# Mask addition moved from TensorE to VectorE's head maxima in two attention layers, with the third retention layer's update regrouped

## The edit

In the two masked layers the score product no longer has a mask product ahead of it. VectorE's one reduction per group is replaced by four instructions, one per head of 128x128: each adds the mask to the scores, negates, writes the result back to the bank and puts the minimum of it into the head's column of the negated maxima. The mask product ahead of the shifted scores stays. In the third retention layer the gate (tanh of g_xattn[3]) goes into the decayed sums as they are copied out of PSUM; (x - mean) * decayed is formed before the inverse root is there, and the root enters in the multiply-add that updates x; statistics and roots go by halves of four blocks, and so do those of the norm behind it.

```diff
...
+                if q.u.layer.mask:
+                    mask = causal_b[:, 0, :] if q.u.layer is MLA else mask_b[:, q.b, :]
+                    for j in range(QUAD):
+                        h = QUAD * g + j
+                        head = SCORE[g % 2][:, j * P:(j + 1) * P]
+                        m = dve.tensor_tensor_reduce(head, head, mask, -1.0, 3.0e38, ALU.add, ALU.min, neg_max[:, q.e, h:h + 1])
+                    m.then_inc(max_done, 1)
+                    return
                 dve.tensor_reduce(neg_max[:, q.e, QUAD * g:QUAD * (g + 1)], SCORE[g % 2][:, :].rearrange("p (h k) -> p h k", h=QUAD),
                                   AX_X, ALU.max, negate=True).then_inc(max_done, 1)
...
-                dst, mask = SCORE[g % 2], q.u.layer.mask
-                if mask:
-                    masked(q, dst, 0)
-                pe.matmul(dst[:, :], q_st[:, q.e, g, :], k_blk[:, q.e, g, :], start=not mask, stop=True, skip_group_check=True).then_inc(s_ready, 1)
+                pe.matmul(SCORE[g % 2][:, :], q_st[:, q.e, g, :], k_blk[:, q.e, g, :], start=True, stop=True).then_inc(s_ready, 1)
...
-                    act.activation(decayed[:, 4 * th:4 * th + 4, :], bank[2 + th][:, :].rearrange("p (b k) -> p b k", k=P), ACT.Copy).then_inc(set_act, 1)
+                    act.activation(decayed[:, 4 * th:4 * th + 4, :], bank[2 + th][:, :].rearrange("p (b k) -> p b k", k=P), ACT.Copy,
+                                   scale=tgs[:, 3:4]).then_inc(set_act, 1)
...
-            inverse_root(F2.m0, NB)
-            inverse_root(L3.m0, NB)
-            inverse_root(F3.m0, NB)
+            inverse_root(F2.m0, 0, NB)
+            for blk in (L3, F3):
+                for th in range(NH):
+                    inverse_root(blk.m0 + th, 4 * th, 4)
...
-                if blk is L3:
-
-                    for th in range(NH):
-                        cut = slice(4 * th, 4 * th + 4)
-                        dve.wait_ge(xn_ready, blk.a0 + th + 1)
-                        dve.tensor_tensor(sq[:, cut, :], xn[:, cut, :], decayed[:, cut, :], ALU.mult).then_inc(l3_mul, 1)
-                    for th in range(NH):
-                        cut = slice(4 * th, 4 * th + 4)
-                        dve.wait_ge(l3_mul, th + 1)
-                        dve.scalar_tensor_tensor(x[:, cut, :], sq[:, cut, :], tgs[:, 3:4], x[:, cut, :], ALU.mult, ALU.add).then_inc(l3_done, 1)
+
+            def last_moments(th, ready):
+
+                cut = slice(4 * th, 4 * th + 4)
+                dve.wait_ge(*ready)
+                for b in range(4 * th, 4 * th + 4):
+                    m = dve.bn_stats(st6[:, b, :], x[:, b, :])
+                link(m)
+                for b in range(4 * th, 4 * th + 4):
+                    m = dve.bn_aggr(mv[:, b, :], st6[:, b, :])
+                link(m)
+                dve.tensor_scalar(ve[:, cut], mv[:, cut, 1], EPS, None, ALU.add).then_inc(moments_ready, 1)
+
+            def decay_products(th):
+
+                for b in range(4 * th, 4 * th + 4):
+                    m = dve.scalar_tensor_tensor(sq[:, b, :], x[:, b, :], mv[:, b, 0:1], decayed[:, b, :], ALU.subtract, ALU.mult)
+                m.then_inc(l3_mul, 1)
+
+            def add_decayed(th):
+
+                dve.wait_ge(l3_mul, th + 1)
+                dve.wait_ge(rstd_ready, L3.m0 + th + 1)
+                for b in range(4 * th, 4 * th + 4):
+                    m = dve.scalar_tensor_tensor(x[:, b, :], sq[:, b, :], rstd[:, b:b + 1], x[:, b, :], ALU.mult, ALU.add)
+                m.then_inc(l3_done, 1)
+
+            def last_rows(th):
+
+                dve.wait_ge(rstd_ready, F3.m0 + th + 1)
+                for b in range(4 * th, 4 * th + 4):
+                    m = dve.tensor_scalar(x_row[:, b, :], x[:, b, :], mv[:, b, 0:1], rstd[:, b:b + 1], ALU.subtract, ALU.mult)
+                m.then_inc(xn_ready, 1)
+
+            def last_norms():
+
+                for th in range(NH):
+                    last_moments(th, (ffn_done, 7))
+                for th in range(NH):
+                    decay_products(th)
+                for th in range(NH):
+                    add_decayed(th)
+                    last_moments(th, (l3_done, th + 1))
+                for th in range(NH):
+                    last_rows(th)
...
-            normed_inputs(L3)
-            normed_inputs(F3)
+            last_norms()
```

More of the change, by code:

```diff
@@ L135 @@
 F2 = Ffn("f2", 20, 20, 19, 17, 24, 4)
-L3 = Ffn("l3x", 22, None, 20, 18, None, None)
-F3 = Ffn("f3", 24, 22, 21, 19, None, 4)
+L3 = Ffn("l3x", None, None, 20, 18, None, None)
+F3 = Ffn("f3", 22, 22, 22, 20, None, 4)
 PARTS0 = NH * E0
@@ L484, in _, with inverse_root @@
         def _(pool):
-            def inverse_root(m, n):
+            def inverse_root(m, first, n):
+                cut = slice(first, first + n)
                 pool.wait_ge(moments_ready, m + 1)
-                pool.tensor_tensor(rstd[:, 0:n], ve[:, 0:n], neg_half[:, 0:n], ALU.pow).then_inc(rstd_ready, 1)
+                pool.tensor_tensor(rstd[:, cut], ve[:, cut], neg_half[:, cut], ALU.pow).then_inc(rstd_ready, 1)
             pool.memset(neg_half[:, :], -0.5).then_inc(set_pool, 1)
@@ L593, in _ @@
             attention(SECOND, -1)
-            inverse_root(F1.m0, NB)
+            inverse_root(F1.m0, 0, NB)
             def gather(blk, j):
@@ L758, in stack_queries, with masked @@
                 stack(0, part).then_inc(queries_ps, 1)
[L760 to L768, removed]
+            def masked(q, dst):
+                mask = causal_b[:, 1:2, :] if q.u.layer is MLA else mask_t[:, q.b:q.b + 1, :]
+                pe.matmul(dst[:, :].rearrange("p (g k) -> p g k", g=NG), ident_b[:, :], mask.broadcast_to([P, NG, P]), start=True, stop=False, skip_group_check=True)
             def scores(q, g):
@@ L798, in shifted @@
                 if mask:
-                    masked(q, dst, 1)
+                    masked(q, dst)
                 pe.matmul(dst[:, :], k_st[:, q.u.k % 2, q.e, g, :], q_blk[:, q.e, g, :], start=not mask, stop=False, skip_group_check=True)
@@ L1641, in normed_inputs @@
             def normed_inputs(blk):
-                if blk is L3:
[L1644 to L1648, removed]
+                ready = [(resid_done, blk.r0 + b + 1) for b in range(NB)]
                 variance([(ready[b], x[:, b, :]) for b in range(NB)])
@@ L1652, in normed_inputs @@
                 dve.wait_ge(rstd_ready, blk.m0 + 1)
+                rows = x_row if blk is F1 else xn
                 for b in range(NB):
[L1654 to L1657, removed]
+                    m = dve.tensor_scalar(rows[:, b, :], x[:, b, :], mv[:, b, 0:1], rstd[:, b:b + 1], ALU.subtract, ALU.mult)
```

## What the kernel has to compute

```python
def _layernorm(x, axis=-1, eps=1e-05):
    m = jnp.mean(x, axis=axis, keepdims=True)
    v = jnp.var(x, axis=axis, keepdims=True)
    return (x - m) / jnp.sqrt(v + eps)

# mla, 16 heads of 8
scores = jnp.einsum('bqhd,bkhd->bhqk', qq, kk) * scale
scores = jnp.where(causal[None, None], scores, jnp.finfo(scores.dtype).min)
probs = jax.nn.softmax(scores, axis=-1)
...
# _L2_xattn_ref, 16 heads of 8
scores = jnp.einsum('bhqd,bhkd->bhqk', q, k) / math.sqrt(DK)
scores = jnp.where(mask[:, None, :, :] == 0, jnp.float32(-1000000000.0), scores)
p = jax.nn.softmax(scores, axis=-1)
...
# _L3_xattn_ref: r_t = 0.9 r_(t-1) + k_t v_t
return q * jnp.swapaxes(rs, 0, 1)
...
x = x + jnp.tanh(g_xattn[3]) * _L3_xattn_ref(_layernorm(x, axis=-1), ctx_1024, ctx_1024)
x = x + jnp.tanh(g_ffn[3]) * _L3_ffn_ref(_layernorm(x, axis=-1), ...)
```

## Where the time went without the edit

| | before |
|---|---|
| median of 3 runs | 658.6 us (656.32 to 662.84) |
| profiled execution, its own time | 661.38 us |
| its span in the profile | 659.6 us |
| TensorE matmul, busy | 524.0 us (79%) |
| VectorE, busy | 359.6 us (55%) |
| ScalarE, busy | 254.8 us (39%) |
| GpSimd, busy | 164.5 us (25%) |

### One profiled run, no edit

How to read it: one execution, slowest core, us unless ns; L and a number is a source line. 1 busy time by engine, 2 the same in 40 slices (tenths; PEclk the granted TensorE clock), 3 DMA queues, 4 the chain that set the end, 5 groups by cost and what they waited for, 6 DMA issues and landing times. The chain is left out here.

```text
span 659.6 us, 12624 instructions
## 1 busy us (share of the span) xinstructions
PE 524.0 (79%) x4432; PEld 375.7 (57%) x4432; DVE 359.6 (55%) x1041; ACT 254.8 (39%) x514; POOL 164.5 (25%) x202
## 2 busy tenths in 40 slices
PE   3898999998899899979984688389995713399991
PEld 2566666665666555746643577156653213299991
DVE  4556686766455378776655211356554174466532
ACT  2255665545345632346551132135553501122331
POOL 3104261526221010010000474200000000355641
PEclk9999999989899999999995599679998575599996
DMA  8334222122122000123302476122220002499963
GB/s 239 69 84 110 61 53 67 43 56 61 30 55 62 6 1 0 27 67 77 74 17 64 156 237 200 41 52 61 58 58 1 0 0 65 150 329 306 301 189 107
DMA packets 69377, 59.91 MB, mean 91 GB/s; under 512 B 8674, under 2 KB 59620, under 8 KB 69316
## 3 DMA queue, kind: packets, MB, share of 16 engines
q1 hardware_dynamic: 65124, 52.93, 28.6%
q0 software_dynamic: 2432, 4.99, 2.8%
q10 hardware_dynamic: 1760, 1.19, 0.6%
HBM read 35.62 MB, written 4.59 MB: 61 GB/s over the span
## 5 line engine op out<-in xcount | busy, mean ns | idle before, releaser
L1260 ACT ACTIVATE probs<-bank 128x512 f32<-128x512 f32 x160 | 95.5, 597 | 104.4 <-PE bank L802 103.2
L1518 DVE TENSOR_REDUCE neg_max<-bank 128x4 f32<-128x512 f32 x160 | 107.3, 687 | 24.2 <-PE bank L783 22.5
L783 PE MATMUL bank<-k_blk,q_st 128*128 128x512 f32 x160 | 86.1, 543 | 5.8 <-issue 2.6
L800 PE MATMUL bank<-q_blk,k_st 128*128 128x512 f32 x160 | 81.8, 511 | 0.8 <-DVE max_t L1524 0.6
L802 PE MATMUL bank<-max_t,selm 128*128 128x128 bf16 x640 | 65.1, 225 | 0.0
L812 PE MATMUL bank<-probs,v_pad 128*32 128x128 f32 x1280 | 59.4, 282 | 4.3 <-ACT probs L1260 4.2
L802 PEld LDWEIGHTS bank<-max_t,selm 128*128 128x128 bf16 x640 | 37.2, 100 | 38.5 <-issue 37.6
L736 PE MATMUL bank<-qk_hi,sel 128*128 128x256 f32 x144 | 43.6, 326 | 12.8 <-POOL qk_lo L521 4.9
L601 POOL DMA_INDIRECT x_slot<-table,gather_of x38 | 36.8, 969 | 54.1 <-issue 30.0
L812 PEld LDWEIGHTS bank<-probs,v_pad 128*32 128x32 f32 x1280 | 27.6, 108 | 28.6 <-ACT probs L1260 14.6
L535 POOL COPY v_pad<-v_st 128x128 f32<-128x128 f32 x32 | 11.4, 357 | 127.6 <-PE bank L812 116.4
(11 more groups left out here) (322 smaller groups left out, 1063.9 us busy)
## 6 DMA issues: line engine op xcount, KB each, us to landing
q_blk<-q_st SPq DMA_DIRECT2D x160, 64.0 KB, 2.1
k_blk<-k_st SPq DMA_DIRECT2D x128, 64.0 KB, 2.0
w_all<-in_w SPq DMA_DIRECT2D x16, 512.0 KB, 4.5
hid<-in_w SPq DMA_DIRECT2D x15, 512.0 KB, 5.0
w_all<-in_w SPq DMA_DIRECT2D x8, 256.0 KB
hid<-in_w SPq DMA_DIRECT2D x8, 256.0 KB, 4.5
ctx_t<-in_w SPq DMA_DIRECT2D x4, 512.0 KB
table<-x_row SPq DMA_DIRECT2D x6, 256.0 KB, 2.6
```

Of the source, the lines that this page charges most:

```text
L783: pe.matmul(dst[:, :], q_st[:, q.e, g, :], k_blk[:, q.e, g, :], start=not mask, stop=True, skip_group_check=True).then_inc(s_ready, 1)
L800: pe.matmul(dst[:, :], k_st[:, q.u.k % 2, q.e, g, :], q_blk[:, q.e, g, :], start=not mask, stop=False, skip_group_check=True)
L1260: act.activation(probs[:, g, :], SHIFT[g % 2][:, :], ACT.Exp, scale=q.u.layer.scale).then_inc(exp_done, 1)
L1518: dve.tensor_reduce(neg_max[:, q.e, QUAD * g:QUAD * (g + 1)], SCORE[g % 2][:, :].rearrange("p (h k) -> p h k", h=QUAD), AX_X, ALU.max, neg ...
```

## A guess before measuring

It took TensorE as busiest in both masked layers, with VectorE paying for its relief, and the third layer's update as a serial VectorE chain: 658.6 - 2 (attention) - 2.5 (third layer), about 654 us, range 643 to 672.

## On the chip

Change in run time: -0.65%.

| | before | after |
|---|---|---|
| median | 659.22 us (15 runs, 654.26 to 662.84) | 654.66 us (15 runs, 651.88 to 659.11) |
| ratio | | 0.9935, 95% interval 0.9912 to 0.9958 |
| span of the profiled execution | 659.6 us | 654.0 us |
| TensorE matmul, busy | 524.0 us | 517.1 us |
| VectorE, busy | 359.6 us | 382.5 us |

The kernel is 4.3 us faster (659.2 us times 0.0065; 2.8 to 5.8 us by the interval). TensorE lost 6.9 us of busy time and VectorE gained 22.9 us.

A forecast was written before the change was run, and what follows sets the result against it.

The forecast's parts named there:

- The main mechanism: Masked attention layers: TensorE, busiest engine, loses 64 mask products while VectorE pays; third layer's serial VectorE chain shortens.
- the attention part: Both masked attention layers: one mask product per group leaves TensorE, VectorE takes four instructions; about 2 us gained together.
- The price of VectorE's group: Masked layers: four instructions with read-out take 1.1 to 1.6 us a group, likeliest 1.25, replacing a 0.69 us reduction.
- The worth of a mask product: Masked layers, TensorE: 0.22 us each, 0.9 us a step, 14 us in all if TensorE alone set the pace.
- That VectorE's price is hidden: Masked layers: VectorE's step rises to 6.7 to 8.7 us against TensorE's 8.2 us; VectorE cannot fill its step.
- One break-even: Both masked layers: the attention change stops paying near 1.35 us of VectorE a group.
- The third layer's term: Third layer's serial VectorE chain: most GpSimd root waits hidden, one full pass gone, per-block instructions costing part; about 2.5 us gained.
- The strongest way to be slower: Masked layers: at 1.6 us a group VectorE is the bottleneck, 16 steps cost 18 us, less 2.5: 674 us.

## Review

### Why the forecast time was right, with terms in it that were wrong and cancelled

The kernel got 4.3 us faster, to 654.7 us, where 654 us was forecast. The main mechanism held: in the key-masked layer TensorE sets the pace, a mask product leaves it and VectorE's additional work hides behind it, and the third layer's serial chain gets shorter. These two pieces are the main cause of the measured gain: 3.9 us between the first and the last maxima of the key-masked layer and 2.9 us in the third layer, while the causal layer lost 0.6 us. Their sum of 6.2 us comes from one pair of traces, whose spans differ by 5.6 us; the timed gain lies between 2.8 and 5.8 us.

The forecast had 2 us for both attention layers together and 2.5 us for the third. Inside the attention part two sizes were wrong, in opposite directions, and the two layers were wrongly taken as alike. The steps of a layer are measured below from one VectorE instruction that completes a step's maxima to the next such one.

- **The price of VectorE's group was forecast too high.** It was put at 1.1 to 1.6 us, likeliest 1.25 us, because no row priced the read-out of the maximum. It is 1.0 us: 0.25 us a head from start to start, since the read of the accumulator (141 ns, one for each of the 256 additions) runs beside the next head's addition. The Trainium skill states in "VectorE: DVE Perf Modes", section "Two Vector instructions with no wait between them", that an operation that also writes out its accumulator is two instructions, the main one and an accumulator read. The trace agrees, with 256 of each.

- **The worth of a mask product was forecast too high.** It was put at 0.22 us, half of what mask and score product occupied together. In the key-masked layer it was 0.15 us: with a product of zeros of the same size put back ahead of each score product, the layer's last six steps, 24 groups, took 3.58 us more (49.55 against 45.97 us). Without the four instructions on VectorE it was 0.16 us (49.55 us with the mask products, 45.60 us without them). A product half as wide cost 0.060 us, not 0.11, so 0.05 to 0.07 us of a product ahead is hidden in time that the score product needs anyway. The likely holder of that time is its weight load of 0.19 us, which in the kernel before started together with the mask product (450.38). TensorE of the changed kernel, start and duration:

```profile
465.64 0.48 PE L777 MATMUL bank<-k_blk,q_st 128*128 128x512 f32 x1
465.96 0.38 PE L684 MATMUL bank<-const,xn 128*128 128x128 f32 x2
```

  The score product alone occupies 0.32 us from start to start, where it and the mask together occupied 0.45 us: 0.13 us for the mask by this pair. The kernel before showed the same in its unmasked layers, where 38 of 60 score products with no idle time behind them took 0.31 to 0.33 us to the next start; that row, and not half of a pair, prices the mask product:

```profile
110.70 0.48 PE L783 MATMUL bank<-k_blk,q_st 128*128 128x512 f32 x1
111.01 0.40 PE L800 MATMUL bank<-q_blk,k_st 128*128 128x512 f32 x1
```

  That the weight load holds the rest is argued from the order of the records; the runs show only the amounts. The Trainium skill says in "TensorE: Matmul & The Clock Gate", section "Back-to-back issue gap", that the spacing of matmuls is set by weight load and matmul together. The 0.32 us here is compatible with that but does not show it, and the sustained spacing of about 131 ns that the section gives for 512 columns was not reached.

- **That VectorE's price is hidden held in one layer only.** One break-even, 1.35 us a group, was given for both layers, without a sum behind it. In the key-masked layer VectorE was all but free at 1.0 us: with plain maxima and no masks the last six steps took 45.60 us against 45.97 us, and with the product put back as well 49.55 us against 49.56 us before. With two more such instructions behind each group, about 1.43 us, the relief was used up: seven steps took 60.50 us against 60.55 us before. In the causal layer 1.0 us a group cost 3.0 to 3.1 us over eight steps, by two pairs (78.10 against 74.97 us without a product ahead, 80.50 against 77.48 us with one), more than the 2.6 us that TensorE's relief gave. With 3.4 us gained in both layers together at 1.0 us and 7.5 us lost at 1.43 us, a straight line between the two puts the common break-even near 1.13 us, an estimate. So at the forecast's likeliest price of 1.25 us attention would have lost some 3 us by that line, not gained 2.

- **What the causal layer waits for was not looked at.** The forecast had TensorE busy for 77 of its 84 us and did not ask what the other 7 us were. Its TensorE idles in the step behind the layer's first maxima until GpSimd has made the low parts of queries and keys. GpSimd works a serial chain for them, in which an inverse root of 2.9 us stands ahead, and VectorE releases that root (by h_ve) in its own order, behind a group's maxima. GpSimd, start and duration, before and after:

```profile
146.97 2.91 POOL L550 TENSOR_TENSOR h_rstd<-h_ve,neg_half 128x16 f32<-128x16 f32 x1 [0.88 <-DVE h_ve L1549]
...
151.75 1.41 POOL L521 TENSOR_TENSOR qk_lo<-qk_f,qk_hi 128x256 fp32r<-128x256 f32 x2
```

```profile
148.58 2.91 POOL L551 TENSOR_TENSOR h_rstd<-h_ve,neg_half 128x16 f32<-128x16 f32 x1 [1.41 <-DVE h_ve L1552]
...
153.36 1.41 POOL L522 TENSOR_TENSOR qk_lo<-qk_f,qk_hi 128x256 fp32r<-128x256 f32 x2
```

  VectorE of the kernel after: the reduction that leads to h_ve starts behind the last maximum at 148.02, 0.85 us after GpSimd had finished its input (o_sq, 146.77 to 147.17); before the change it started 0.31 us after that.

```profile
147.77 0.33 DVE L1518 CUSTOM_DVE_ANT_0 bank<-bank,causal_b 128x128 f32<-128x128 f32 x1
...
148.02 0.28 DVE L1551 TENSOR_REDUCE h_var<-o_sq 128x16 f32<-128x128 f32 x1
148.33 0.17 DVE L1552 TENSOR_SCALAR h_ve<-h_var 128x16 f32<-128x16 f32 x1
```

  GpSimd's wait ahead of this root follows VectorE's price: 0.66 to 0.88 us in the three kernels with the plain reduction, 1.40 to 1.42 us in the three with four instructions a group, 2.23 us with six. From the maxima of the step before (141.73 and 142.97) to the end of the chain it is 11.4 us before and 11.8 us after, while TensorE came there earlier. Its wait grew from 1.8 to 3.0 us:

```profile
153.30 0.36 PE L736 MATMUL bank<-qk_hi,sel 128*128 128x256 f32 x1 [1.76 <-POOL qk_lo L521]
```

```profile
154.91 0.55 PE L738 MATMUL bank<-qk_hi,sel 128*128 128x256 f32 x1 [2.96 <-POOL qk_lo L522]
```

  Behind the longer wait TensorE ran at half clock. The granted clock is the third number from the end, right behind the wait, before and after:

```profile
153.30:156.70 3.40, 3.40 (x26) 2.71 (x26) 2.17 (x8) 1.19 (x2) 0.92 (x1) 1.00 0.06 14
```

```profile
154.90:158.30 3.40, 3.39 (x16) 2.79 (x17) 2.09 (x12) 0.60 (x1) 0.45 (x1) 0.52 0.00 0
```

  The same run of products, from the one that waited to the transposes behind it, took 1.73 us before (153.30 to 155.03) and 3.17 us after (154.91 to 158.08). This step alone grew from 12.04 to 14.17 us, more than the 1.55 us by which the other seven steps of the layer together got shorter.

  Relief and price each did this by itself. With TensorE's relief alone (plain maxima, no masks) the wait was 2.21 us and the step took 13.28 us; with VectorE's price alone (four instructions a group, and a product of zeros put back ahead of each score product) 2.29 us and 14.15 us. In the 3.0 us behind the wait the granted clock was 0.60 and 0.63. In the two kernels with neither the wait was 1.76 us, the clock stayed at 1.00 and the step took 12.04 us. So 2.1 of the 3.0 us that the price cost with a product in place lie in this one step, and the relief's 2.6 us are what it kept after losing 1.2 us there. That the longer wait brought the clock down is argued from these traces; no run changed the wait alone.

- **The third layer's term held, with parts that were not as forecast.** 2.5 us were forecast, 2.88 us measured. Both waits of 1.75 us for GpSimd's roots are gone, 3.5 us, and not only most of them. But VectorE's own work in the chain, which was to get shorter by part of a full pass, grew by 0.6 us, from 11.77 to 12.39 us (15.27 us less the two waits, and the chain after, which has none). The routing starts as long after the last rows as before, so that all of the 2.88 us got that far.

- **The strongest way to be slower did not come true, but it was closer than it was priced.** It needed 1.6 us a group and gave 674 us, which the stated range of 643 to 672 us did not even hold. The kernel at about 1.43 us a group already took 668.18 us in one execution against 659.8 us before; in its trace the causal layer took 7.5 us more than before (85.02 us), the key-masked layer's seven steps the same.

That the sum came out near the measured time is in good part luck. A lower price on VectorE and a smaller relief on TensorE lie on opposite sides of it, and one attention layer gained 3.9 us while the other lost 0.6 us, where 2 us were forecast for both; the pieces as traced, 6.2 us, lie further from the 4.5 us forecast than the timed 4.3 us.

### What to carry to other kernels

The worth of a product that is taken off a full TensorE is what the stream behind it closes up by, not its own columns: here 0.15 us of 0.22 us. Work moved to an engine with idle time is free only where nothing on the path waits for that engine's order: the same 0.3 us more a group were all but free in one layer (0.4 us in six steps) and cost 3 us in eight steps of another, in which VectorE, in its own order, releases a chain on GpSimd that TensorE waits for. So one break-even for two stages is one too few; look in each for the wait that ends last.

### What the runs showed of the hardware

An addition with its reduction over 128x128 out of PSUM, written back in place, takes 0.25 us from start to start with its accumulator read overlapped, no more than a three-operand instruction of that size without a read-out (1.12 us for four, the last of them 0.34 us long, so 0.26 us from start to start). A 0.69 us reduction over four heads is thus replaced for 0.3 us more. And a wait of 3.0 us on TensorE was followed by more lost time: the products behind it ran at a granted clock of 0.52 for 3.4 us, 1.4 us more for the same work. At this place in the seven kernels the clock stayed at 1.00 behind the two waits of 1.76 us and was 0.50 to 0.63 over 3.0 us behind the five of 2.21, 2.29, 2.71, 2.96 and 4.08 us.
